# From the eighth step of the row normalisation on, Pool scales and clips one of each step's four node tiles, ACT the other three

### What does this kernel compute?

```python
h = jnp.maximum(_layernorm(x, axis=-1), 0.0)      # x: 12500 x 128; no gain, no bias
x = x + gnn(h, edge_index, edge_attr_64, ...)     # two layers, 200000 edges, dst sorted

def _dmpnn_layer(x, src, dst, edge_attr, W_msg, Wih, Whh, bih, bhh):
    msg = jnp.concatenate([x[src], edge_attr], axis=-1) @ W_msg.T
    agg = jax.ops.segment_sum(msg, dst, num_segments=n_nodes)
    return _gru_cell(agg, x, Wih, Whh, bih, bhh)
```

### What was edited?

For the steps from index 7 on, ACT's loop ends one tile earlier, and Pool treats the fourth tile, in two `tensor_scalar` instructions in place: multiply and add, then, behind a semaphore, the maximum with zero. Pool does this behind its clearing of `edgeT` and ahead of the gathers. SyncE's store of such a step waits for both engines, TensorE's loop for Pool's last tile too. In the same place ACT no longer leaves out its Relu work in every fourth round once seven steps are done.

```diff
@@ SyncE
                     for i in range(LN_STEPS):
                         sp.wait_ge(ln_relu, i + 1)
+                        if i >= POOL_FROM:
+                            sp.wait_ge(pool_relu, i - POOL_FROM + 1)
                         for a, b in PARTS:
                             sp.dma_start(by_node(h_table)[a:b, i * LN_C:(i + 1) * LN_C, :],
@@ Pool
             nc.gpsimd.memset(edgeT[0:D, :], 0.0).then_inc(edge_zeroed, 1)
 
+            for c in range(POOL_FROM, LN_STEPS):
+                t = (c + 1) * LN_T - 1
+                pool.wait_ge(ln_shift, c + 1)
+                nc.gpsimd.tensor_scalar(hr[:, t, :], hr[:, t, :], rstd[:, t:t + 1], shift[:, t:t + 1],
+                                        ALU.mult, ALU.add).then_inc(pool_scaled, 1)
+                pool.wait_ge(pool_scaled, c - POOL_FROM + 1)
+                nc.gpsimd.tensor_scalar(hr[:, t, :], hr[:, t, :], 0.0, None, ALU.max).then_inc(pool_relu, 1)
+
@@ TensorE
             pe.wait_ge(ln_relu, LN_STEPS)
+            pe.wait_ge(pool_relu, LN_STEPS - POOL_FROM)
@@ ACT
-                if 2 <= i and relued < LN_STEPS and (i % 4 != 3 or i >= LN_STEPS):
+                if 2 <= i and relued < LN_STEPS and (i % 4 != 3 or i >= LN_STEPS or relued >= POOL_FROM):
                     c = relued
                     relued += 1
                     act.wait_ge(ln_shift, c + 1)
-                    for t in range(c * LN_T, (c + 1) * LN_T):
+                    for t in range(c * LN_T, (c + 1) * LN_T - (c >= POOL_FROM)):
```

More of the change, by code:

```diff
@@ L27 @@
 X_LOADS = (1, 1, 2, 3, 4, 5, 5, 4)
+POOL_FROM = 7
 EPS = 1e-5
@@ L281, in build @@
         ln_relu = sem("ln_relu")
+        pool_scaled = sem("pool_scaled")
+        pool_relu = sem("pool_relu")
         h_stored = sem("h_stored")
```

### What did one profiled run look like?

How to read it: one execution, slowest core, us unless ns; L and a number is a source line. 1 busy time by engine, 2 the same in 40 slices (tenths; PEclk the granted TensorE clock), 3 DMA queues, 4 the chain that set the end, 5 groups by cost and what they waited for, 6 DMA issues and landing times.

```text
span 3196.4 us, 74048 instructions
## 1 busy us (share of the span) xinstructions
PE 2436.1 (76%) x20375; PEld 2156.7 (67%) x20376; DVE 1526.9 (48%) x4894; ACT 727.8 (23%) x2049; POOL 2321.4 (73%) x2386
## 2 busy tenths in 40 slices
PE   1888878788888889898847667677767777777777
PEld 1777767777777777787737666566666666666665
DVE  7644444544555554555524343443434444444544
ACT  6211212122222222232221112112212122222222
POOL 3777777777777777777537777777777777777772
PEclk9978888889889898898878778778878788787787
DMA  7333333333333333333252222222222222222221
GB/s 200 95 87 89 91 87 89 91 88 91 91 92 89 89 96 91 87 96 85 74 115 54 55 57 59 55 58 59 61 57 59 61 62 62 61 61 61 64 63 40
DMA packets 352773, 249.44 MB, mean 78 GB/s; under 512 B 226511, under 2 KB 314839, under 8 KB 352479
## 3 DMA queue, kind: packets, MB, share of 16 engines
q0 software_dynamic: 74496, 152.46, 18.8%
q1 hardware_dynamic: 255117, 70.98, 10.7%
q10 hardware_dynamic: 22866, 22.53, 2.4%
HBM read 226.51 MB, written 19.20 MB: 77 GB/s over the span
## 4 chain that ended last, share of the span: by engine, by line
POOL 45%; PE 23%; issue 18%; DVE 5%; DMA 2%; DVEq 2%; ACT 2%; ACTq 1%; POOLq 1%; SPq 1%
POOL rows L667 45%; PE ps_v L768 6%; PE ps_win L808 5%; PE ps_win L792 3%; DVEq L1191 1%; PE ps_d L872 1%; PE ps_b L886 1%; PE ps_b L885 1%; PE ps_d L901 1%; DMA rows<-h_table,idx 1%; DMA rows<-x_table,idx 1%; PE ps_a L892 1%; ACT hr L1377 1%; DVEq L1221 1%; PE ps_c L894 1%
## 5 line engine op out<-in xcount | busy, mean ns | idle before, releaser
L667 POOL DMA_INDIRECT rows<-x_table,idx x1156 | 1147.6, 993 | 408.9 <-issue 346.9
L667 POOL DMA_INDIRECT rows<-h_table,idx x1156 | 1149.6, 994 | 402.2 <-issue 348.9
L808 PE MATMUL ps_win<-onehot,rows 128*128 128x80 f32 x4624 | 750.3, 314 | 395.3 <-DMA rows<-x_table,idx 291.4
L808 PEld LDWEIGHTS ps_win<-onehot,rows 128*128 128x128 f32 x4624 | 667.4, 222 | 454.9 <-issue 229.6
L768 PE MATMUL ps_v<-hr,a_blk 125*128 125x128 f32 x4800 | 702.8, 315 | 0.0
L768 PEld LDWEIGHTS ps_v<-hr,a_blk 125*128 125x128 f32 x4800 | 686.1, 231 | 0.0
L1119 DVE SCALAR_TENSOR_TENSOR v_hot<-v_cur,lane 128x42 bf16<-128x42 f32 (+13 forms) x1180 | 435.9, 425 | 187.6 <-PE ps_q L761 175.9
L1403 ACT COPY a_blk<-ps_q 125x224 f32<-125x224 f32 (+5 forms) x504 | 223.6, 480 | 1202.5 <-PE ps_q L761 1121.8
L792 PE MATMUL ps_win<-onehot,attr 128*64 128x80 f32 x3128 | 311.5, 252 | 121.0 <-DVE onehot L1134 81.6
L792 PEld LDWEIGHTS ps_win<-onehot,attr 128*64 128x64 f32 x3128 | 258.2, 148 | 164.5 <-DVE onehot L1134 89.3
L1134 DVE TENSOR_TENSOR onehot<-lane,rel 128x320 f32<-128x320 f32 x682 | 338.6, 496 | 23.4
(11 more groups left out here) (189 smaller groups left out, 1758.6 us busy)
## 6 DMA issues: line engine op xcount, KB each, us to landing
attr<-in_edge_attr_dram SPq DMA_DIRECT2D x390, 128.0 KB
rows<-h_table,idx POOLq DMA_INDIRECT x1156
rows<-x_table,idx POOLq DMA_INDIRECT x1156
dst_in<-in_dst_dram SPq DMA_DIRECT2D x678, 2.0 KB
idx<-in_src_dram SPq DMA_DIRECT2D x576, 2.0 KB
x_table<-out_sb ACTq DMA_DIRECT2D x50, 125.0 KB
attr<-in_x_dram ACTq DMA_DIRECT2D x50, 125.0 KB
out_dram<-out_sb ACTq DMA_DIRECT2D x50, 125.0 KB
```

Of the source, the lines that this page charges most:

```text
L667: nc.gpsimd.indirect_dma_start(out=rows[0:parts, s, j, :], out_offset=None, in_=table[:, :], in_offset=bass.IndirectOffsetOnAxis(ap=idx[0: ...
L808: mm = nc.tensor.matmul(ps_win[r % 2][:, 0:WIN], rows[0:parts, rr, j, :], onehot[0:parts, r % 2, j, :], start=(j == 0), stop=(j == TILES - 1))
```

### What were the times without the change?

| | us |
|---|---|
| median of 3 runs | 3199.79 (3197.80 to 3202.44) |
| the profiled execution, its own time | 3198.12 |
| its span | 3196.4 |
| busy: TensorE matmul / Pool / DVE / ACT | 2436.1 / 2321.4 / 1526.9 / 727.8 |
| chain of waits, share of the span | POOL 45%, PE 23%, issue 18%, DVE 5% |

### Faster or slower?

Change in run time: +0.51%.

The changed kernel takes 3216.28 us (median of 5 runs, 3214.80 to 3222.36) against 3202.44 us (5 runs, 3197.80 to 3205.70, those of the table above among them) for the kernel before: a ratio of 1.0051, 95% interval 1.0037 to 1.0066. The ratio comes from all runs and need not be the quotient of the medians. The kernel is slower by half a per cent; the forecast was no change. The profiled execution took 3216.28 us, its span is 3214.6 us, 18.2 us more than before.

What follows compares the result with a forecast made beforehand. It took ACT to pace the normalisation's end, and the chain to run from its last root through DVE and TensorE to Pool's waiting gather. The earlier root gave 3199.8 - 1.1 = 3198.7 us, range 3193.5 to 3203.5.

Steps and rivals of the forecast that it cites:

- the forecast was no change: Whole kernel: 3198.7 us, within 0.2% of 3199.8; chances same 0.88, faster 0.08, slower 0.04.
- the rounds of ACT: End of normalisation: three Relu and a root per round, about 1.36 us; last root near 52.5 instead of 53.54.
- the first gather start up to 9 us earlier: Stores before the gathers: they could end up to 9 us earlier, and the first gather, at 71.38, with them.
- lost in the ring: Pool's gathers: earlier ones fill the ring and wait for a place; of 9 us all but about 1.1 is lost.
- a select of 0.29 us: Pool's two new instructions per step, priced by a 128x128 select: about 0.7 us with the wait, inside a round.
- what reaches the end: Chain from ACT's last root through DVE and TensorE to Pool: only the earlier last root counts, about 1.1 us.
- the sum itself: Whole kernel: 3199.8 less 1.1 us for the earlier last root gives 3198.7 us.
- The way to slower that it did name: Pool ahead of gathers: 2 us per instruction, 36 of them, gathers some 30 us late, about 3230 us; slower 0.04.

### Why was the prediction wrong?

The main cause of the slower time: once Pool has executed a `tensor_scalar`, the program's 2312 gathers take 8 ns longer each in the median, 952 ns instead of 944, and Pool's gathers are the largest part of the chain that sets the end (45% of the span before, 47% after). 8 ns x 2312 = 18.5 us; the span of the profiled execution grew by 18.2 us, the median time by 13.8 us, and the ratio of 1.0051 stands for 16.3 us. With Pool's 36 instructions alone, ACT unchanged, the kernel took 1.0056 of the time before (1.0035 to 1.0078); with a single pair of them 1.0058 (1.0040 to 1.0075); with ACT's part alone, nobody treating the fourth tile, 0.9996 (0.9982 to 1.0009); with 36 small memsets at the same place 1.0000 (0.9985 to 1.0015).

A longer gather goes straight into the time because Pool issues them almost without a pause for anybody. Its idle time ahead of gathers (us, number of gaps) that is put down to TensorE is 16.0 us in 46 gaps of the kernel before, of which about 0.30 us each stands between any two gathers:

```profile
  PE ps_win L808: 14.8, 42
  PE ps_win L792: 1.2, 4
```

After the change it is 13.2 us in 40 gaps: Pool does not wait longer for TensorE. TensorE's granted clock, as a share of full speed averaged over the span, was 0.827 after and 0.834 before, but it does not go with the gathers: with Pool's 36 instructions alone it was 0.832 at 952 ns, with the instruction in a branch that is never taken 0.830 at 944 ns.

Point by point:

- The prediction let the rounds of ACT shrink to an estimated 1.36 us, the last square root come at 52.5 and ACT's Relu work end near 58.5. Measured: 1.34 us, 52.88 and 58.93. Right for ACT; the last root came 0.66 us earlier than before, where about 1.1 had been forecast.
- It let the first gather start up to 9 us earlier. It started 1.5 us earlier, 69.84 instead of 71.38. SyncE's issue of the 50 stores, the first rows below before and the second after, sets this: it takes 24.09 us, 0.48 us a store, where it had taken 27.31, starts 1.28 us later, and so ends at 66.55 instead of 68.49, long behind ACT's end at 58.93. This step missed; it did not make the kernel slower.

```profile
41.18 27.31 SPq L564 DMA_DIRECT2D h_table<-hr  x50
```

```profile
42.46 24.09 SPq L569 DMA_DIRECT2D h_table<-hr  x50
```

- It said that an earlier first gather would be lost in the ring, because a gather, at 134.08 in the kernel before, waits there for a place that TensorE's sums free. That gather did not in fact stand longer than others: it began 0.30 us behind the one ahead of it, as most gathers do, so its place came free just in time. An earlier start does meet a wait. In the changed kernel the 36th gather, at 116.64, is 1.50 us ahead, and the 37th, at 118.96, then stood 1.36 us for TensorE's sums; in the kernel before, the 37th, at 119.90, stood 0.55. From there the lead is 0.94 us. The direction held; the loss of most of 9 us was not put to the test, as the first gather came only 1.5 us earlier. The rows below are of the kernel before:

```profile
118.14 1.20 POOL L667 DMA_INDIRECT rows<-h_table,idx  x1 [0.31 <-issue]
119.90 1.05 POOL L667 DMA_INDIRECT rows<-h_table,idx  x1 [0.55 <-issue]
...
134.08 0.94 POOL L667 DMA_INDIRECT rows<-h_table,idx  x1 [0.30 <-PE ps_win L808]
```

- It priced Pool's instructions by a select of 0.29 us, about 0.7 us to a step with the wait, hidden inside a round. They took 0.45 and 0.53 us, a pair takes 1.07 us from start to end and fits into the round of 1.34 us, and Pool was done at 54.74, before ACT. The price was low and the conclusion held.
- It let what reaches the end be about 1.1 us less. ACT's part alone measured 3198.97 us against 3202.07, which is no difference beyond its interval: the estimate fits, and a saving is not shown.
- The step that failed is the sum itself, which said that what reaches the end is the earlier last root, about 1.1 us. It took for granted, without a reason, that Pool's new instructions leave everything behind them as it was, and so put the change of the gathers' own duration at nothing. That duration went from 944 to 952 ns, together 18.5 us, some 17 times the 1.1 us that the sum was about. The way to slower that it did name, new instructions so long that the gathers start late, did not happen.

What makes the gathers longer inside Pool stays open. The runs show that it is not the number of instructions, the semaphores or the waits (the 36 memsets), nor the presence of the instruction in the program: with a `tensor_scalar` maximum in a branch that is never taken the gathers stayed at 944 ns and the ratio was 1.0004 (0.9990 to 1.0018). They show that the kind of operation and its place count: 36 instructions that add zero with `tensor_tensor` gave 947 ns and 1.0031 (1.0018 to 1.0045), a `tensor_scalar` pair behind the last gather 947 ns and 1.0027 (1.0015 to 1.0039). In these two kernels 3 ns on 2312 gathers make 6.9 us, less than the 9.9 and 8.6 us that the ratios stand for; the rest is not accounted for.

They also suggest that something outlasts the execution: with the pair behind the last gather, the small memsets at the start of the program took 88 ns instead of 93. An earlier execution of the same program would explain it, but none is in a trace, and that run was made on another chip than the other experiments. With `tensor_tensor` the memsets stayed at 93 ns while the gathers grew, so the two signs are not one.

The Trainium skill, page "GPSIMD Engine Reference", section 2.1 "Instruction dispatch", says that each Q7 core of Pool runs a small resident dispatcher, which takes an instruction, finds the entry for its operation and calls it. No run here shows the dispatcher; what the traces show is that the durations of unchanged instructions depend on what Pool executes elsewhere (88 or 93 ns, 944 to 952 ns). The Trainium skill, page "Advanced Engine Details and Errata", section "Sequencer Memory", lists an instruction cache of 16 KB for the Q7 cores. No run here shows the cache; that different code in it costs the gathers their 8 ns is only argued.

### What carries over to other kernels?

Where one instruction is issued thousands of times on the chain, a few ns more in each can outweigh any work that is moved at the start: compare its median in the two traces first, here 944 against 952 ns. That an engine stands idle does not show that an operation new to it is free there; on Pool, ahead of 2312 gathers, one pair of instructions of about 0.5 us each cost some 18 us. To tell a moved start from a slower steady state, split the span into stretches between landmarks, such as the first and last gather of a layer.

### What did the runs show of the hardware?

- With an executed Pool `tensor_scalar` pair ahead of them, the median indirect gathers of this kernel took 952 ns instead of 944, with a pair behind them 947 ns, with `tensor_tensor` ahead of them 947 ns. Eighteen pairs and one pair gave the same 952 ns.
- In the kernels that execute `tensor_scalar` small Pool memsets take 88 ns instead of 93, from the first microseconds of the program on, also where the pair stands only behind the last gather; with `tensor_tensor` they take 93 ns. That an earlier execution leaves this behind is the likely reading, and not shown.
- Pool's `tensor_scalar` on a 125x128 f32 tile takes 0.45 us with two operations and per-partition operands, and 0.53 us for the maximum with zero.
